# A graph attention kernel: the last two tiles arrive as one part of 256 columns, and the last packs and decodes change their order

**Profiler page.** The page is one execution under the profiler, slowest core; times in us unless marked ns, Lnnn a source line. Parts: engine busy times, 40 slices in busy tenths (PEclk is TensorE's granted clock), DMA queues, the critical chain, the costliest instruction groups (busy, mean ns, idle before and its releaser), DMA issues.

```text
span 861.0 us, 17433 instructions
## 1 busy us (share of the span) xinstructions
PE 457.5 (53%) x6062; PEld 439.7 (51%) x6062; DVE 490.2 (57%) x2058; ACT 174.5 (20%) x313; POOL 441.0 (51%) x422
## 2 busy tenths in 40 slices
PE   0456534455665535545555645545566685565643
PEld 0455424455655535545555545535566675565643
DVE  5642138541865368642865277644875878377652
ACT  1131203212222212221221212121322222212210
POOL 1252303642665537650664537650767567457473
PEclk9995556666666666676666666676676677757666
DMA  8999999999999999999999999999999999999521
GB/s 238 403 395 399 387 405 404 393 397 395 392 392 390 397 380 386 399 379 373 383 388 382 390 391 386 394 389 361 370 370 367 346 370 376 363 336 297 134 54 33
DMA packets 127475, 305.26 MB, mean 355 GB/s; under 512 B 11511, under 2 KB 53399, under 8 KB 127376
## 3 DMA queue, kind: packets, MB, share of 16 engines
q1 hardware_dynamic: 105072, 273.75, 85.5%
q0 software_dynamic: 13600, 26.21, 9.5%
q10 hardware_dynamic: 8720, 4.20, 1.7%
HBM read 299.69 MB, written 8.65 MB: 358 GB/s over the span
## 4 chain that ended last, share of the span: by engine, by line
DMA 84%; SPq 7%; DVE 2%; PE 2%; issue 2%; POOL 1%; ACT 0%; POOLq 0%; DVEq 0%; ACTq 0%
DMA ring<-in_adj 82%; SPq L417 5%; DMA x_all<-in_x 1%; POOL gathered L469 1%; SPq L366 1%; PE ps_edge L565 1%; DVE of_target L868 0%; PE ps_edge L510 0%; DVE edge_rows L829 0%; PE ps_edge L580 0%; SPq L394 0%; DMA gathered<-node_table,src_idx 0%; PE ps_misc L501 0%; POOLq L139 0%; PE ps_sum L580 0%
## 5 line engine op out<-in xcount | busy, mean ns | idle before, releaser
L469 POOL DMA_INDIRECT gathered<-node_table,src_idx x384 | 405.4, 1056 | 329.4 <-DVE src_idx L1021 179.9
L522 PE MATMUL ps_codes<-pack_w,ring 128*128 128x22 bf16 x4096 | 127.1, 177 | 289.0 <-DMA ring<-in_adj 283.1
L522 PEld LDWEIGHTS ps_codes<-pack_w,ring 128*128 128x128 bf16 x4096 | 118.8, 101 | 301.7 <-DMA ring<-in_adj 228.7
L565 PE MATMUL ps_edge<-row_steps,of_target 128*128 128x149 f32 x768 | 177.7, 415 | 16.3 <-ACT of_target L728 16.3
L565 PEld LDWEIGHTS ps_edge<-row_steps,of_target 128*128 128x128 f32 x768 | 166.6, 295 | 17.5 <-ACT of_target L728 17.5
L909 DVE MAX8 top_code<-codes 128x8 f32<-128x352 f32 x64 | 30.4, 516 | 126.2 <-ACT codes L680 109.0
L580 PE MATMUL ps_sum<-gathered,edge_rows 128*128 128x132 f32 x744 | 94.6, 287 | 6.7 <-DVE gathered L1047 6.7
L580 PEld LDWEIGHTS ps_sum<-gathered,edge_rows 128*128 128x128 f32 x744 | 92.9, 201 | 6.9 <-DVE gathered L1047 6.9
L737 ACT COPY edge_rows<-ps_edge 128x894 f32<-128x894 f32 x64 | 57.9, 905 | 142.8 <-PE ps_edge L565 142.8
L1047 DVE TENSOR_TENSOR gathered<-gathered 128x1536 f32<-128x1536 f32 (+1 forms) x33 | 56.4, 1710 | 1.1
L728 ACT ACTIVATE of_target<-const_sb,row_steps 128x768 f32<-128x768 f32 x64 | 56.5, 927 | 1.1
(11 more groups left out here) (125 smaller groups left out, 523.2 us busy)
## 6 DMA issues: line engine op xcount, KB each, us to landing
ring<-in_adj SPq DMA_DIRECT2D x96, 2048.0 KB
ring<-in_adj SPq DMA_DIRECT2D x16, 1536.0 KB
ring<-in_adj SPq DMA_DIRECT2D x32, 512.0 KB
ring<-in_adj SPq DMA_DIRECT2D x16, 1024.0 KB
ring<-in_adj SPq DMA_DIRECT2D x32, 256.0 KB
gathered<-node_table,src_idx POOLq DMA_INDIRECT x384, 2.6
out<-z_out ACTq DMA_DIRECT2D x31, 128.0 KB, 6.9
node_table<-gathered POOLq DMA_DIRECT2D x12, 264.0 KB, 7.0
```

What stands on the lines that cost most here:

```text
L469: pool.indirect_dma_start(gathered[:, u, b, 0:ROW], None, table[:, :], bass.IndirectOffsetOnAxis(src_idx[:, u, b:b + 1], 0), bounds_check= ...
L522: last = pe.matmul(ps_codes[:, n // TWO % STAGES, at_code:at_code + CPC], halves[:, s, t, b, :, 1], pack_w[:, t, :], start=(t == 0), stop= ...
L565: last = pe.matmul(ps_edge[:, 2 * b + e // 3, (e % 3) * LW:(e % 3 + 1) * LW], of_target[:, b, e * P:(e + 1) * P], row_steps[:, u, b, ROW_A ...
```

**Old kernel.**

| What | Value |
|---|---|
| Median of three runs | 862.11 us |
| Profiled execution, its time | 862.76 us |
| Profiled execution, its span | 861.0 us |
| Busy: PE / DVE / ACT / POOL | 457.5 / 490.2 / 174.5 / 441.0 us |
| DMA, mean over the span | 355 GB/s |
| Chain that ended last: transfers of `adj` | 82% of the span |

**Task.**

```python
def _L0_gnn_ref(x, adj_matrix, weight, att_src, att_dst, bias):
    h_prime = (x @ weight.T).reshape(n, heads, f_out)
    alpha_src = jnp.sum(h_prime * att_src, axis=-1)
    alpha_dst = jnp.sum(h_prime * att_dst, axis=-1)
    C = alpha_src[None, :, :] + alpha_dst[:, None, :]
    adj_t = adj_matrix.T[..., None]
    tau = adj_t * jnp.exp(jnp.maximum(0.2 * C, C))
    tau_sum = jnp.sum(tau, axis=1, keepdims=True)
    att_weights = tau / tau_sum
    z = jnp.einsum('mnh,nhf->mhf', adj_t * att_weights, h_prime)
    return z.reshape(n, heads * f_out) + bias
h = jnp.maximum(_layernorm(x, axis=-1), 0.0)
x = x + _L0_gnn_ref(h, adj, weight, att_src, att_dst, bias)
```

**Modification.** The last two tiles, which came one after the other with 128 columns each, two parts a tile, come together with 256 columns, in four parts. The share of the packs in each pair of the taper is set anew. Of these four, one is packed before the steps of pair 30, one before the sum of pair 29 and two after it, and both tiles of the last pair are decoded one by one after `pick_sources` of pair 30 and the logits, finish and weigh behind it. ScalarE copies the steps and marks the edges of the first tile of each pair before the exponentials of an earlier pair.

```diff
-TAPER = (6, 2, 4, 2, 1, 1)
+TAPER = (6, 2, 4, 2, 2)
...
-                   (16, 18, 18, 19), (19, 20, 21, 21), (21, 23, 23, 24), (24, 26, 26, 27),
-                   (27, 29, 30, 31), (31, 32, 32, 33), (33, 34, 35, 36))
+                   (16, 17, 17, 17), (17, 19, 19, 20), (20, 22, 22, 22), (22, 24, 24, 24),
+                   (24, 29, 29, 29), (29, 31, 31, 31), (31, 33, 33, 33))
+    LAST_PACKS = (33, 34, 36)
...
 # TensorE
             last = here[-1]
-            steps(last, 0)
-            spread(last, 0)
-            steps(last, 1)
-            spread(last, 1)
+            pack_taper(LAST_PACKS[0], LAST_PACKS[1])
             sum_edges(lagged(last, 2))
+            pack_taper(LAST_PACKS[1], LAST_PACKS[2])
+            for b in range(PAIR):
+                steps(last, b)
+                spread(last, b)
             sum_edges(lagged(last, 1))
...
 # ScalarE, each pair of the taper (and of the bands before, likewise)
                 keep_taper_codes(first, before_steps)
+                keep_steps(at)
+                mark_edges(at, 0)
                 exponentials(lagged(at, 2))
-                keep_steps(at)
+                mark_edges(at, 1)
...
 # ScalarE, the last pair
             last = here[-1]
-            keep_steps(last, 0)
-            keep_edges(last, 0)
+            keep_taper_codes(LAST_PACKS[0], LAST_PACKS[1])
             exponentials(lagged(last, 2))
-            keep_steps(last, 1)
             store(lagged(last, 3))
-            keep_edges(last, 1)
+            keep_taper_codes(LAST_PACKS[1], LAST_PACKS[2])
+            for b in range(PAIR):
+                keep_steps(last, b)
+                mark_edges(last, b)
+                keep_edges(last, b)
             exponentials(lagged(last, 1))
...
 # VectorE
             last = here[-1]
-            decode(last, find_codes(last, 0), 0)
             pick_sources(lagged(last, 1))
-            decode(last, find_codes(last, 1), 1)
             logits(lagged(last, 2))
             finish(lagged(last, 3))
             weigh(lagged(last, 2))
+            decode(last, find_codes(last, 0), 0)
+            decode(last, find_codes(last, 1), 1)
             for b in range(PAIR):
                 pick_sources(last, b)
```

More of the change, by code:

```diff
@@ L130, in gat_kernel @@
     assert STAGED <= 512 and CHUNKS % (TWO * STAGES) == 0
-    assert BP % EDGE_BUFFERS == 0 and CHUNKS % RING == 0 and sum(TAPER) % WIDE == 0 and TAPER[-2:] == (1, 1)
+    assert BP % EDGE_BUFFERS == 0 and CHUNKS % RING == 0 and sum(TAPER) % WIDE == 0 and TAPER[-1] == PAIR
     assert len(TAPER_ORDER) == (BANDS - FULL + 1) * BP - 1 and (FULL - 1 - FIRST_BANDS) % 2 == 0
@@ L336, in gat_kernel @@
         taper = list(taper_chunks())
-        assert len(taper) == TAPER_ORDER[-1][-1]
+        assert len(taper) == LAST_PACKS[-1] and TAPER_ORDER[-1][-1] == LAST_PACKS[0]
         def covering(tiles):
@@ L726, in keep_steps, with mark_edges @@
                     act.wait_ge(S["edges_spread"], 2 * q)
-                for b in range(tiles.start, tiles.stop):
-                    nc.scalar.activation(of_target[:, b, :], edge_mid, ACT.Sign, bias=row_steps[:, u, b, 0:1]
-                                         ).then_inc(S["of_target_ready"], 1)
+            def mark_edges(at, b):
+                nc.scalar.activation(of_target[:, b, :], edge_mid, ACT.Sign, bias=row_steps[:, at.pair % 2, b, 0:1]
+                                     ).then_inc(S["of_target_ready"], 1)
             def keep_edges(at, b):
@@ L898, in find_codes @@
                 if at.band >= FULL if isinstance(at.band, int) else False:
-                    tiles = q * PAIR + (PAIR if part is None else part + 1)
+                    tiles = q * PAIR + PAIR
                     dve.wait_ge(S["codes_kept"], covering(tiles) // TWO)
```

**Predicted.** Most of the kernel was taken as bound by the adjacency stream, the change acting on its end. The last pairs' chain lost 4.4 us; half of two offsets left about 1.5, giving 863.5 us, range 857.5 to 868.5.

**After the run.** New time over old: 1.0074, so slower.

The kernel became slower: 867.05 us (median of 8 runs, 866.02 to 869.07), against 860.1 us for the kernel before (median of 8, 858.66 to 863.43). The ratio is 1.0074 with a 95% interval from 1.0056 to 1.0093, so about 6.4 us are lost (the medians alone are 6.95 us apart). The profiled execution took 866.88 us, its span 865.0 us.

A forecast was written before the change was run, and what follows sets the result against it.

The forecast's parts named there:

- likeliest case: Whole kernel: 863.5 us, within half a per cent of the kernel before, chance 0.50.
- The earlier landing is lost to the wait before the sum: End of the stream: wider rows bring data earlier, but the sum ahead of the last packs waits for its pair's gathers.
- The start of the chain: Pair two before the last: its gathers end at 806.7 us, from the profile before; freed spreads might bring them earlier.
- The terms from there on: From 806.7 us: landing, logits to weighing, sum, two packs, two decodes and a last step, reaching first-tile gathers at 836.8.
- two decodes: Last pair, after the packs: both tiles decoded, 6.8 us each, ending at 834.3.
- the step to the first gather: Last pair, after decoding: about 2.5 us, an estimate, until the first tile's gathers start at 836.8.
- The landing: Gathers of the pair two before the last: a gather needs 2.6 us to land, giving 809.3.
- two offsets: Against the loss: spreads no longer waiting behind packs, up to 2 us, and a faster-clock sum, about 3 us less.
- a loss of 4.4 us: Last pair: first tile's gathers start at 836.8 us against 832.4 before, with nothing changed from there to the end.
- the clearly slower case: Whole kernel: neither earlier gathers nor a faster sum comes, 867 us; chance of slower 0.28.
- a base of 862.1 us: Whole kernel: starting time to which the clearly slower forecast added 4.4 us and a little for waits between engines.
- The wide part as the cause: Experiments' rival, end of kernel: two decodes in a row keep time within 1.5 us of 867; no chance given.

**Why the prediction was right in direction and wrong in its likeliest case.**

**The main cause.** The change cost 6.4 us (0.74%) because its new order makes packs of data that have already landed (TensorE's step that turns a part of `adj` into codes) stand behind other work on TensorE, in two places: the last pack that pair 30 needs behind the steps and spreads of pair 29 and the sum of pair 27, and the packs of the last two parts behind the sum of pair 29, which waits for VectorE. VectorE's search for codes, and with it GpSimd's next gathers, came late each time. With the packs of the last two parts put ahead of the sum of pair 29 again, and ScalarE's copies of their codes ahead of that pair's exponentials, the kernel took 859.35 us, 1.0009 of the kernel before. With the pack that pair 30 needs put back ahead of the steps of pair 29, and nothing else, it took 863.14 us, 1.0042; that pack ran at 771.9 us there, as soon as its data had landed, against 785.7 in the kernel after. With both it took 855.22 us, 0.9958 of the kernel before, so the rest of the change gains about 3.6 us, and the two placements cost about 10. At the second place TensorE had nothing else to do: in the kernel after it was idle 6.6 us before the sum. At the first it idled 2.7 us ahead of the steps and 1.3 us ahead of the spreads and was busy for most of the rest.

The page "TensorE: Matmul & The Clock Gate" of the Trainium skill (section "Step-by-step: what each phase is for") says that only weight loads are pulled ahead and that the "MATMULs themselves stay in program order". The trace agrees: the 64 matmuls of the packs began at 820.75 us, right after the 4.42 us sum that had waited for the weighing, though with these packs put ahead of the sum they ran at 808.4 us without a wait.

**The earlier landing is lost to the wait before the sum: right.** The prediction said that the sum of pair 29 stands ahead of the last packs and waits for that pair's gathers and weighing. It does in the kernel after: weighing until 816.5, sum 4.42 us, packs 1.75 us, first search at 823.1, with VectorE idle 6.7 us. Nearly all of the stream had arrived by about 800 us.

**The start of the chain: wrong, and this is the step that failed.** The prediction let the gathers of pair 29 end at 806.7 us as before, or up to 2 us earlier, since the spreads no longer wait behind packs. Most of that came: the gap of 1.93 us ahead of pair 28's gathers fell to the 0.30 us that stands between any two gathers. But the same re-set list of packs took the last pack of pair 30 from ahead of the steps of pair 29 to behind the sum of pair 27. VectorE waited 4.5 us for those codes, and the sources of pair 29, picked behind that search, left GpSimd idle for 5.28 us. Its last gather for pair 29 was issued at 810.58 and ended at 811.6, 4.9 us later than before, in a profile whose pair 27 began 1.0 us later. The prediction counted what the re-set list frees, the spreads, and put at nothing what it delays, the search of pair 30.

**The terms from there on: right within 2.6 us.** Foreseen from the end of those gathers to the first gather of the last pair were 30.1 us; 811.6 to 839.1 is 27.5. Of the terms, logits to weighing was 3.7 as foreseen, two decodes 13.6 (823.1 to 836.7) as foreseen, and the step to the first gather 2.4 for 2.5. The landing, taken as 2.6 us from the gather's end, was 1.2: the page's 2.6 us count from the issue, and from its start at 810.58 this gather took 2.2. The sum took 4.42 for 5.65, and the two packs 1.75 for 2.0. Copying the codes cost 0.6 us that was not counted.

After the last pair's first gather the prediction let nothing change, and VectorE's last instruction ended 23.2 us behind its start before and 22.9 us after.

**The likeliest case: wrong.** The prediction took half of two offsets, up to 2 us from freed spreads and about 3 us from a sum at a faster clock, off a loss of 4.4 us, and came to 863.5 us and "within half a per cent". Half of them is 2.5 us, which leaves a loss of 1.9 us and not the 1.5 it took. Of the offsets 1.6 and 1.2 us came, together about what it had taken off, so they were not the reason for the miss. The measured 867.05 is the time it named for the clearly slower case, 867 us, and that agreement is luck: it stands on a base of 862.1 us, 2.0 above the 860.1 of the eight runs, and was meant for a case in which neither offset came. The time got there another way: against the kernel before, the stretch from pair 29's last gather to the last pair's first grew by only 1.9 us (25.6 to 27.5), and what stands before it by 4.9.

**The wide part as the cause: not so.** Since the last two tiles come together, both are decoded in a row at the end. They still are in the kernel of 855.22 us, which has the wide part and is faster than the kernel before.

**What to carry to other kernels.**

Where an engine runs in a fixed order, an instruction whose data have landed should not stand behind one that waits for another engine; ask this of every entry of a schedule list that is re-set, not only of the one it was re-set for. A faster transfer at the end of a stream is worth nothing until the first consumer can start when it lands: here the kernel with the faster transfers beat the one before, by 0.4%, only after the packs at both places had been moved. How much of that gain is the transfers' was not measured. The idle gaps of one engine, summed over the same stretch in both traces, showed this loss (GpSimd 10.4 and 16.7 us), where the busy times hardly moved (VectorE 490.2 and 490.4 us).

**What the runs showed of the hardware.**

Rows of 128 columns of float32 are 512 bytes, rows of 256 columns 1,024. In the window from 780 to 790 us, with 8 gathers beside them in both, transfers with the short rows moved 298 GB/s in the kernel before and those with the long rows 348 in the kernel after, while the DMA share was 1.17 and 1.10. The issues were also smaller, 256 KB and 512 KB, and no run parts the two. The page "DMA: Bandwidth & Descriptors" of the Trainium skill (section "Specifications") gives 512 bytes as the least transfer for line rate; here rows of 512 bytes moved 14% less than rows of 1,024, and the measurement decides.

Gathers landed later while the stream ran, in the kernel after: behind the last gather of pair 27, issued at 772.81 with the stream running, the logits came at 779.12, 6.3 us later; behind the last one of pair 29, issued at 810.58 with the stream ended, 2.2 us later. Both times VectorE waited for the gathers. No run changes the stream alone.

The same sum of 24 matmuls took 2.86 us at 783.0, right behind other matmuls, with a granted clock of 1.00 (2.4 GHz) from 782.9 to 786.0, and 4.42 us at 816.5 after 6.6 us of idle time, with 0.50 (1.2 GHz) from 816 to 817 and a mean of 0.67 from 816.5 to 821.0.
